# A one-layer language tower on one core: the order of evacuation, statistics and prologue work in a slot schedule

## The chip, the cores and the metric

The kernel runs on one core of a Trainium2 chip. The metric is the device time of the whole program in microseconds (us). The engines are TensorE (PE; its weight loads are shown apart as PEld), VectorE (DVE), ScalarE (ACT), GpSimd (POOL) and SyncE (SP), each with its own queue that runs in program order.

## The reference

```
probs = softmax(table[168, 512], axis=1);  h = probs[x]              # x: int [4, 1024]
a = layernorm(h)
q, k, v = a @ Wq.T, a @ Wk.T, a @ Wv.T                               # 16 heads of 32
h = h + (softmax(causal(q k' / sqrt(32))) @ v) @ Wp.T
s = mean(|Wf|);  W3 = clip(round(Wf / (s + 1e-10)), -1, 1) * s
out = h + layernorm(h) @ W3.T + bias                                 # float32 [4, 1024, 512]
```

There are only 168 different tokens. So a query's attention can be worked out over the 168 token ids, each weighted by how often it has occurred so far in the sequence.

## The kernel before

The prologue computes, for the 168 ids, the scores of every id against every id for the 16 heads (`by_id`, stored to memory in four quads of heads, and whole as `score_rows`), the running counts of each id (`lcount`, their logarithm, made by 16 calls of `count(e)` on TensorE and `take_log(e)` on ScalarE), and the values laid out in blocks (`v_blk`). The counts use two banks in turn: `count(e)` waits for the logarithm of `e - 2`. Two power-of-two scales come from the largest magnitudes of `wp` and of the values: VectorE writes `amax` (128 partitions), GpSimd takes the maximum over the partitions (`gmax`, line 301), and `scale_up` works out `up`, `v_one` and `down` from it. `v_one` goes into `v_blk`, so the first `attend` waits for it. GpSimd's fetch of the last quad of rows stands in its queue behind that maximum.

The main part handles 32 tiles of 128 queries in *slots*. Each tile starts 6 slots after the one before it. In slot n of tile 0 (add 6t for tile t) this is done:

- Slots 0 to 5: VectorE adds the counts' logarithm to the gathered score rows and takes the maximum (L595; 3 heads a slot, 1 in slot 5), and ScalarE takes the exponential (L401).
- Slots 3 to 8: TensorE turns 4 blocks of the result (`transpose`, L805; 1 block in slot 8), ScalarE copies them to `WT` (L394).
- Slots 4 to 9: TensorE multiplies 4 blocks with `v_blk` (`attend`, L828; 1 block in slot 9). Heads 0 to 8 sum up in bank `av[0]`, complete after slot 6 (block `SPLIT` = 11); heads 9 to 15 in `av[1]`, complete after slot 9.
- `O_AT`: VectorE divides each half by its denominator and so evacuates the bank (L623, L626). The next tile's first block may not write `av[0]` before (L819), nor its block 11 `av[1]` (L821).
- `OT_AT`: TensorE turns the tile's output (`turn`, L838), ScalarE keeps its high half (L419), VectorE its low half in `OL_AT` (L633). `H_AT`: 12 passes of the output projection (L853) in three slots.
- `N_AT`: VectorE forms the residual `h2` (L643). `ST_AT`: its statistics (L649 to L654), while GpSimd adds the bias (L324) and takes the reciprocal root (L328). `XN_AT`, `XT_AT`, `XL_AT`: normalise (L661), turn (L838), high part (L423) and low part (L667). `Y_AT`: 8 passes with the ternary weights (L853). `OUT_AT`: the sum that is stored (L675).

Within a slot TensorE runs its transposes, then four steps of one `attend` block and a quarter of the passes each, and last the turns. VectorE runs the L595 work first, then the rest in the order of the list. `FIX_AT` adds two VectorE instructions over the counts (L491, L494) in slots 20, 32, 44, 56, 68 and 80, and slots 17 to 20 prepare the ternary weights. Counted modulo 6, a slot holds:

| slot mod 6 | TensorE, beside transposes and attends | VectorE, beside L595 |
|---|---|---|
| 0 | 4 Y passes, output turn | N |
| 1 | 4 Y passes | OL, statistics |
| 2 | 4 H passes (1 transpose block) | XN, OUT |
| 3 | normalised turn (1 attend block) | O first half |
| 4 | 4 H passes | O second half, XL |
| 5 | 4 H passes | none (1 head of L595) |

## Time and profile before

| | us |
|---|---|
| median of 3 runs | 487.39 (486.85 to 488.47) |
| the profiled execution | 488.66 |
| its span, first to last instruction | 486.9 |

The granted clock of TensorE was 0.939 of full speed on average. The span can be read in three stretches: the prologue with the first tiles (to about 96 us), 28 tiles that repeat, and the last slots (from about 459 us), in which no L595 work is left. A row of the timeline gives start and length in us, the instruction with its line, and in brackets how long the engine had been idle and what ended the wait. TensorE's lengths overlap, so its pace is read from starts.

### The profile page before, as it was taken

Reading aid. Unit: us, or ns where it says so; the run is one execution under the profiler, and the core shown is the slowest. Engines: PE = TensorE matmul, PEld = TensorE weight load, DVE = VectorE, ACT = ScalarE, POOL = GpSimd, SP = SyncE. Lnnn points to the kernel's source line nnn. Section 1 sums busy time; section 2 is a strip of 40 time slices with the busy share of each in tenths; the row PEclk is TensorE's granted clock in tenths of the full one; section 3 lists DMA queues with packets and bytes.
Section 4 is the critical chain, followed back from the end, with each engine's and each line's share of the span. In section 5 each row is a group of like instructions: output and inputs, shape, how many; then the busy total and the mean of one; then the engine's idle time right before and its main releaser. Section 6 shows DMA issues by size and latency. Waiting matters only on the chain.

```text
span 486.9 us, 10085 instructions
## 1 busy us (share of the span) xinstructions
PE 426.6 (88%) x3223; PEld 378.2 (78%) x3223; DVE 398.3 (82%) x1526; ACT 322.8 (66%) x820; POOL 141.5 (29%) x157
## 2 busy tenths in 40 slices
PE   2997999798989989898999999999999999999984
PEld 1776998787879878787888888888888888888841
DVE  5744768899986999998789999999999899999663
ACT  5463876577765777675677777777777777777610
POOL 3042201333332323332333333333333333332221
PEclk9997558899997999997999999999999999999996
DMA  7668533434342444444144444445444444451121
GB/s 279 242 199 287 187 115 114 135 125 159 109 141 97 159 157 158 156 158 157 50 155 135 151 150 156 154 153 158 157 158 157 157 159 157 157 157 45 44 65 43
DMA packets 16285, 71.28 MB, mean 146 GB/s; under 512 B 1842, under 2 KB 1874, under 8 KB 12226
## 3 DMA queue, kind: packets, MB, share of 16 engines
q0 software_dynamic: 7520, 52.43, 34.0%
q1 hardware_dynamic: 8714, 18.21, 10.3%
q8 instruction: 26, 0.43, 0.3%
q14 instruction: 25, 0.20, 0.1%
HBM read 58.29 MB, written 12.35 MB: 145 GB/s over the span
## 4 chain that ended last, share of the span: by engine, by line
PE 52%; DVE 30%; issue 11%; ACT 5%; DMA 1%; POOL 0%; DVEq 0%; POOLq 0%; SPq 0%
PE av L828 18%; PE tl L853 18%; DVE rows L595 10%; PE ring L805 8%; DVE parts L633 4%; DVE st L649 4%; ACT parts L419 4%; PE tl L838 3%; DVE wk L626 3%; PE av L716 2%; DVE wv L675 2%; DVE mv L651 1%; DVE nb L595 1%; DVE wk L661 1%; ACT rows L401 1%
## 5 line engine op out<-in xcount | busy, mean ns | idle before, releaser
L828 PEld LDWEIGHTS av<-v_blk,WT 128*128 128x128 f32 x1408 | 243.4, 203 | 50.4 <-issue 34.9
L828 PE MATMUL av<-v_blk,WT 128*128 128x66 f32 (+1 forms) x1408 | 235.5, 259 | 29.0 <-DVE wk L626 29.0
L853 PE MATMUL tl<-packed,parts 128*128 128x512 f16 x640 | 243.6, 391 | 2.8 <-DVE parts L667 1.4
L401 ACT ACTIVATE rows<-rows,nb 128x168 f32<-128x168 f32 x512 | 188.2, 429 | 63.4 <-DVE nb L595 63.4
L595 DVE CUSTOM_DVE_ANT_0 rows<-rows,lcount,neg_one 128x168 f32<-128x168 f32 x512 | 200.7, 442 | 0.5 <-issue 0.3
L394 ACT COPY WT<-ring 128x512 f32<-128x512 f32 x192 | 101.6, 529 | 44.7 <-PE ring L805 44.4
L805 PE MATMUL ring<-ident,rows 128*128 128x128 f32 x672 | 112.5, 287 | 3.3 <-ACT rows L401 3.3
L853 PEld LDWEIGHTS tl<-packed,parts 128*128 128x128 f16 x640 | 102.1, 160 | 8.9 <-DVE parts L667 2.3
L805 PEld LDWEIGHTS ring<-ident,rows 128*128 128x128 f32 x672 | 86.7, 149 | 14.1 <-ACT rows L401 4.2
L324 POOL TENSOR_TENSOR wq<-wv,bias_b 128x512 f32<-128x512 f32 x32 | 43.1, 1346 | 182.7 <-DVE wv L643 172.8
L838 PE MATMUL tl<-ident,wk 128*128 128x128 f32 x256 | 40.7, 283 | 10.7 <-DVE wk L661 10.7
L328 POOL TENSOR_TENSOR rstd<-vs,neg_half 128x1 f32<-128x1 f32 x32 | 21.9, 684 | 83.5 <-DVE vs L654 83.5
L643 DVE SCALAR_TENSOR_TENSOR wv<-tl,down,wq 128x512 f32<-128x512 f32 x32 | 24.0, 751 | 24.6 <-PE tl L853 24.5
L838 PEld LDWEIGHTS tl<-ident,wk 128*128 128x128 f32 x256 | 32.0, 151 | 14.9 <-DVE wk L661 12.5
L595 DVE DVE_READ_ACCUMULATOR2_ANT nb<- 128x1 f32 x512 | 41.7, 81 | 0.0
L633 DVE TENSOR_TENSOR parts<-tl,parts 128x512 f16<-128x512 f32 x32 | 22.1, 691 | 21.6 <-ACT parts L419 21.6
L288 POOL DMA_INDIRECT wq<-probs_by_id,ids_col x32 | 34.0, 1063 | 13.1 <-DMA probs_by_id<-probs 7.2
L283 POOL DMA_INDIRECT rows<-score_rows,ids_col x30 | 29.9, 996 | 22.8 <-PE ring L805 13.1
L419 ACT CAST parts<-tl 128x512 f16<-128x512 f32 x32 | 18.8, 586 | 21.8 <-PE tl L838 21.8
L626 DVE TENSOR_TENSOR wk<-av,rden 128x288 f32<-128x288 f32 x64 | 27.2, 425 | 2.2
L675 DVE SCALAR_TENSOR_TENSOR wv<-tl,thr,wq 128x512 f32<-128x512 f32 x32 | 23.8, 744 | 3.7 <-PE tl L853 3.7
L423 ACT CAST parts<-tl 128x512 f16<-128x512 f32 x32 | 18.1, 565 | 10.8 <-PE tl L838 10.8
(112 smaller groups left out, 242.0 us busy)
## 6 DMA issues: line engine op xcount, KB each, us to landing
out<-wv SPq DMA_DIRECT2D x32, 256.0 KB, 3.1
quad_rows<-by_id SPq DMA_DIRECT2D x4, 441.0 KB
score_rows<-by_id SPq DMA_DIRECT2D x1, 1764.0 KB
wk<-wk_t SPq DMA_DIRECT2D x1, 1024.0 KB, 6.3
wq<-wq_t SPq DMA_DIRECT2D x1, 1024.0 KB, 8.5
wv<-wv_t SPq DMA_DIRECT2D x1, 1024.0 KB, 10.7
wp<-wp_t SPq DMA_DIRECT2D x1, 1024.0 KB, 12.8
wf<-wf_t SPq DMA_DIRECT2D x1, 1024.0 KB, 14.3
```

The lines of the kernel that those rows point to most:

```text
L288: nc.gpsimd.indirect_dma_start(prow[:, t % 2, :], None, probs_dram[:, :], bass.IndirectOffsetOnAxis(ids_col[:, t:t + 1].bitcast(U32), 0)). ...
L324: nc.gpsimd.tensor_tensor(h2b[:, t % 2, :], h2[:, t % 2, :], bias_b[:], ALU.add).then_inc(s_h2b, 1)
L394: nc.scalar.copy(WT[:, m % NWT, 0:nblk, :], ring[m % NRING][:, 0:nblk * P].rearrange("p (a i) -> p a i", i=P)).then_inc(s_ring_out, 1)
L401: ex = nc.scalar.activation(w, w, ACT.Exp, bias=nb[:, n % 4, a:a + 1], scale=-1.0)
L419: nc.scalar.copy(o_hi[:, t % 2], tl[t % NTL][:].rearrange("p (c i) -> p c i", c=KC)).then_inc(s_ohi, 1)
L595: mx = nc.vector.tensor_tensor_reduce(w, w, lcount[:, t // TPB, t % TPB, :], neg_one[:, 0:1], BIG, ALU.add, ALU.min, nb[:, n % 4, a:a + 1])
L626: nc.vector.tensor_tensor(o32[:, s, HD * h0:HD * h1].rearrange("p (h d) -> p h d", d=HD), a[:, :, 0:HD], rden[:, s, h0:h1].unsqueeze(2).to ...
L633: nc.vector.tensor_tensor(o_lo[:, t % 2], tl[t % NTL][:].rearrange("p (c i) -> p c i", c=KC), o_hi[:, t % 2], ALU.subtract).then_inc(s_olo, 1)
L805: mm = nc.tensor.transpose(ring[m % NRING][:, step * P:step * P + P], rows[:, t % NROW, k * P:k * P + P], ident[:])
L828: mm = nc.tensor.matmul(av[b][:, at:at + V1 * (1 + two)], WT[:, m % NWT, step, :], v_blk[:, k // UB, k % UB, :, :].rearrange("p s d -> p ( ...
L838: mm = nc.tensor.transpose(tl[t % NTL][:, c * P:c * P + P], src[:, t % 2, c * P:c * P + P], ident[:])
L853: mm = nc.tensor.matmul(tl[t % NTL][:], a[:, s, c, :], b[:, c, :], start=(i == 0), stop=(i == len(passes) - 1))
```

## The change

The first half of a tile's output is evacuated in slot 7 instead of 9; the second stays in slot 10. The turn of the output moves from slot 12 to 11, OL from 13 to 12, the H passes from 14, 16, 17 to 13, 15, 16, the residual from 18 to 17. The statistics, and GpSimd's addition and root, move from slot 19 into the residual's slot 17. XN moves from 20 to 19; XT and XL stay in 21 and 22; the Y passes move from 24, 25 to 23, 24 and OUT from 26 to 25. Modulo 6:

| slot mod 6 | TensorE, beside transposes and attends | VectorE, beside L595 |
|---|---|---|
| 0 | 4 Y passes | OL |
| 1 | 4 H passes | O first half, XN, OUT |
| 2 | none (1 transpose block) | none |
| 3 | 4 H passes, normalised turn (1 attend block) | none |
| 4 | 4 H passes | O second half, XL |
| 5 | 4 Y passes, output turn | N, statistics (1 head of L595) |

In the prologue the counts 6 to 15 come in pairs between other products. The maximum over partitions leaves GpSimd: VectorE reduces `amax` to `pmax`, TensorE turns it to two rows, VectorE reduces each row and spreads it over 128 columns, and a product with the identity brings it back to all partitions. `scale_up` moves from slot 1 to slot 3, each part of `v_blk` beside it a slot later or in the same slot, and the first `attend` waits for 8 parts of `v_blk` instead of 5.

```diff
     LT, LA = 3, 4
-    O_AT = (LA + UNITS - 1, LA + UNITS)
-    OT_AT = O_AT[1] + 2
+    O_AT = (LA + SPLIT // UB + 1, LA + UNITS)
+    OT_AT = O_AT[1] + 1
     OL_AT = OT_AT + 1
     H_AT = {OL_AT + 1: range(0, 4), OL_AT + 3: range(4, 8), OL_AT + 4: range(8, 12)}
     N_AT = OL_AT + 5
-    ST_AT = N_AT + 1
-    XN_AT = ST_AT + 1
-    XT_AT = XN_AT + 1
+    XN_AT = N_AT + 2
+    XT_AT = XN_AT + 2
     XL_AT = XT_AT + 1
-    Y_AT = {XL_AT + 2: range(0, 4), XL_AT + 3: range(4, 8)}
-    B_AT = ST_AT
-    OUT_AT = XL_AT + 4
+    Y_AT = {XL_AT + 1: range(0, 4), XL_AT + 2: range(4, 8)}
+    OUT_AT = XL_AT + 3
...
@@ -296,10 +293,6 @@
 
             pool.wait_ge(s_idcol, 2)
             for q in range(QUADS):
-                if q == QUADS - 1:
-                    pool.wait_ge(s_amax, 4)
-                    nc.gpsimd.partition_all_reduce(gmax[:].rearrange("p a b -> p (a b)"),
-                                                   amax[:].rearrange("p a b -> p (a b)"), P, ABSMAX).then_inc(s_gmax, 1)
                 pool.wait_ge(s_quad[q], 16)
...
-                if (t := tile_at(n, B_AT)) is not None:
+                if (t := tile_at(n, N_AT)) is not None:
                     pool.wait_ge(s_h2, t + 1)
                     wait(pool, s_out, t - 1)
                     nc.gpsimd.tensor_tensor(h2b[:, t % 2, :], h2[:, t % 2, :], bias_b[:], ALU.add).then_inc(s_h2b, 1)
-                if (t := tile_at(n, ST_AT)) is not None:
...
@@ -369,15 +361,15 @@
             keep_k(0)
             keep_k(1)
             keep_scores(0)
-            for e in (6, 7, 8):
+            for e in range(6, 10):
                 take_log(e)
             keep_k(2)
             keep_scores(1)
-            for e in (9, 10, 11):
+            for e in range(10, 14):
                 take_log(e)
             keep_k(3)
             keep_scores(2)
-            for e in (12, 13, 14, 15):
+            for e in range(14, 16):
                 take_log(e)
 
...
@@ -519,11 +511,21 @@
                     nc.vector.tensor_reduce(amax[:, 1, r:r + 1], v_t[:, 2 * r:2 * r + 2, 0:T], AX.XY, ALU.max,
                                             apply_absolute_value=True).then_inc(s_amax, 1)
 
+            def reach_of_partition():
+                dve.wait_ge(s_amax, 4)
+                nc.vector.tensor_reduce(pmax[:], amax[:], AX.X, ALU.max).then_inc(s_pmax, 1)
+
+            def reach_of_all():
+
+                across = tl[0][0:2, 0:P]
+                dve.wait_ge(s_pmaxt, 1)
+                nc.vector.tensor_reduce(kmax[:], across, AX.X, ALU.max).then_inc(s_kmax, 1)
+                dve.wait_ge(s_kmax, 1)
+                nc.vector.tensor_scalar(kmax_row[:], across, kmax[:, 0:1], None, ALU.max).then_inc(s_row, 1)
+
             def scale_up():
-                dve.wait_ge(s_gmax, 1)
-                nc.vector.tensor_reduce(kmax[:], gmax[:], AX.X, ALU.max).then_inc(s_kmax, 1)
-                dve.wait_ge(s_kmax, 1)
-                nc.vector.tensor_scalar(kmag[:], kmax[:], 1e-18, None, ALU.max).then_inc(s_kmax, 1)
+                dve.wait_ge(s_kmax_ps, 1)
+                nc.vector.tensor_scalar(kmag[:], tl[0][:, P:P + 2], 1e-18, None, ALU.max).then_inc(s_kmax, 1)
...
@@ -600,12 +602,17 @@
                     keep_scores(3)
                 if n == 1:
                     reach_of_v()
+                    reach_of_partition()
+                if n == 2:
+                    make_v_blocks(0)
+                    reach_of_all()
+                if n == 3:
+                    make_v_blocks(1)
                     scale_up()
                     make_ones()
-                    make_v_blocks(0)
-                if n in (2, 3):
-                    make_v_blocks(n - 1)
                 if n == 4:
+                    make_v_blocks(2)
+                if n == 5:
                     normalize_probs()
                 if n in FIX_AT:
...
-
-                if (t := tile_at(n, ST_AT)) is not None:
-                    s = t % 2
                     dve.wait_ge(s_h2, t + 1)
                     nc.vector.bn_stats(st[:, s, :], h2[:, s, :]).then_inc(s_st, 1)
...
@@ -754,22 +758,35 @@
             queries(0)
             keys(1)
             score_quad(0)
-            for e in (6, 7, 8):
-                count(e)
+            count(6)
+            count(7)
             queries(1)
+            count(8)
+            count(9)
             keys(2)
             score_quad(1)
-            for e in (9, 10, 11):
-                count(e)
+            count(10)
+            count(11)
             queries(2)
+            count(12)
+            count(13)
             keys(3)
             score_quad(2)
-            for e in (12, 13, 14, 15):
-                count(e)
+            count(14)
+            count(15)
             queries(3)
             values(0)
             score_quad(3)
             values(1)
+
+            def spread_reach(step):
+                if step == 0:
+                    pe.wait_ge(s_pmax, 1)
+                    nc.tensor.transpose(tl[0][0:2, 0:P], pmax[:], ident[:]).then_inc(s_pmaxt, 1)
+                else:
+                    pe.wait_ge(s_row, 1)
+                    nc.tensor.matmul(tl[0][:, P:P + 2], kmax_row[:], ident[0:2, 0:2], start=True, stop=True,
+                                     skip_group_check=True).then_inc(s_kmax_ps, 1)
 
...
@@ -814,7 +831,7 @@
                 if step == 0:
                     pe.wait_ge(s_ring_out, m + 1)
                     if t == 0:
-                        pe.wait_ge(s_vblk, 3 * (u // 2) + 5)
+                        pe.wait_ge(s_vblk, 8 if u < 4 else 11)
                 if k == 0:
                     wait(pe, s_o, 2 * t - 1)
                 if k == SPLIT:
@@ -858,6 +875,8 @@
                 if n == LA:
                     for r in range(3):
                         place_values(r)
+                        if r:
+                            spread_reach(r - 1)
                 if (u := unit_at(n, LT)) is not None:
                     for step in range(STEPS):
                         transpose(*u, step)
```

## Rows read from the trace of the kernel before

**Rows 1.** The page: busy time of each engine, and TensorE's granted clock in 40 slices

```profile
PE 426.6 (88%) x3223; PEld 378.2 (78%) x3223; DVE 398.3 (82%) x1526; ACT 322.8 (66%) x820; POOL 141.5 (29%) x157
...
PEclk9997558899997999997999999999999999999996
```

**Rows 2.** Who waited for whom, whole span: us in total, times, longest

```profile
PE av L828 <- DVE wk L626: 29.0, 28, 1.2
...
PE tl L838 <- DVE wk L661: 10.7, 8, 2.8
...
PE tl L691 <- ACT lcount L343: 2.2, 3, 0.7
```

**Rows 3.** Timeline of TensorE, steady stretch: start, us, instructions, idle before

```profile
292.59 0.38 PE L828 MATMUL av<-v_blk,WT 128*128 128x33 f32 x2 [1.00 <-DVE wk L626]
...
298.28 0.60 PE L838 MATMUL tl<-ident,wk 128*128 128x128 f32 x4
...
298.72 0.60 PE L805 MATMUL ring<-ident,rows 128*128 128x128 f32 x4
...
300.67 0.27 PE L805 MATMUL ring<-ident,rows 128*128 128x128 f32 x1
...
303.40 0.66 PE L805 MATMUL ring<-ident,rows 128*128 128x128 f32 x4
...
305.06 0.38 PE L828 MATMUL av<-v_blk,WT 128*128 128x33 f32 x2 [1.00 <-DVE wk L626]
```

**Rows 4.** Timeline of VectorE, then of GpSimd, same stretch

```profile
296.33 0.75 DVE L643 SCALAR_TENSOR_TENSOR wv<-tl,down,wq 128x512 f32<-128x512 f32 x1 [0.56 <-PE tl L853]
...
297.31 1.40 DVE L595 CUSTOM_DVE_ANT_0 rows<-rows,lcount,neg_one 128x168 f32<-128x168 f32 x1
...
299.54 0.69 DVE L633 TENSOR_TENSOR parts<-tl,parts 128x512 f16<-128x512 f32 x1 [0.50 <-ACT parts L419]
...
297.17 1.34 POOL L324 TENSOR_TENSOR wq<-wv,bias_b 128x512 f32<-128x512 f32 x1 [5.16 <-DVE wv L643]
```

**Rows 5.** Timeline of the first tile's addition on GpSimd, and VectorE's statistics beside it

```profile
83.82 1.65 POOL L324 TENSOR_TENSOR wq<-wv,bias_b 128x512 f32<-128x512 f32 x1 [9.98 <-issue]
...
84.86 0.68 DVE L649 BATCH_NORM_STATS2 st<-wv 128x6 f32<-128x512 f32 x1
```

**Rows 6.** Timeline of ScalarE: the high part of a tile's turned output

```profile
98.75 0.59 ACT L419 CAST parts<-tl 128x512 f16<-128x512 f32 x1 [0.58 <-PE tl L838]
...
193.06 0.59 ACT L419 CAST parts<-tl 128x512 f16<-128x512 f32 x1 [0.58 <-PE tl L838]
...
206.84 0.59 ACT L419 CAST parts<-tl 128x512 f16<-128x512 f32 x1 [0.58 <-PE tl L838]
...
236.22 0.59 ACT L419 CAST parts<-tl 128x512 f16<-128x512 f32 x1 [0.58 <-PE tl L838]
...
461.17 0.59 ACT L419 CAST parts<-tl 128x512 f16<-128x512 f32 x1 [1.56 <-PE tl L838]
```

**Rows 7.** Timeline of TensorE with the clock fallen

```profile
226.77 0.60 PE L828 MATMUL av<-v_blk,WT 128*128 128x33 f32 x2 [1.22 <-DVE wk L626]
```

**Rows 8.** Timeline of TensorE: attends, and passes, that follow one another directly

```profile
82.89 1.00 PE L828 MATMUL av<-v_blk,WT 128*128 128x33 f32 x8
...
83.73 0.28 PE L805 MATMUL ring<-ident,rows 128*128 128x128 f32 x1
...
465.32 2.96 PE L853 MATMUL tl<-packed,parts 128*128 128x512 f16 x12
...
468.11 0.60 PE L838 MATMUL tl<-ident,wk 128*128 128x128 f32 x4
```

**Rows 9.** Timeline of the first 50 us: TensorE, then VectorE

```profile
42.62 2.32 PE L788 MATMUL tl<-ident,v_t 128*128 128x32 f32 x10
...
47.62 1.12 PE L805 MATMUL ring<-ident,rows 128*128 128x128 f32 x4 [2.68 <-ACT rows L401]
...
43.42 0.16 DVE L524 TENSOR_REDUCE kmax<-gmax 128x2 f32<-128x4 f32 x1 [4.65 <-POOL gmax L301]
```

More of the change, by code:

```diff
@@ L12 @@
 U32 = mybir.dt.uint32
-ABSMAX = bass.bass_isa.ReduceOp.absmax
 RADD = bass.bass_isa.ReduceOp.add
@@ L135, in lm_tower_kernel @@
         amax = sb("amax", [P, 2, 2], F32)
-        gmax = sb("gmax", [P, 2, 2], F32)
-        kmax = sb("kmax", [P, 2], F32)
+        pmax = sb("pmax", [P, 2], F32)
+        kmax = sb("kmax", [2, 1], F32)
+        kmax_row = sb("kmax_row", [2, P], F32)
         kmag = sb("kmag", [P, 2], F32)
@@ L192, in lm_tower_kernel @@
         s_quad = [sem(f"quad_stored{q}") for q in range(QUADS)]
-        s_amax, s_gmax, s_kmax, s_up, s_one, s_downs, s_down = (
-            sem(n) for n in ("amax_set", "gmax_set", "kmax_set", "up_set", "one_set", "downs_set", "down_set"))
+        s_amax, s_pmax, s_pmaxt, s_row, s_kmax_ps, s_kmax, s_up, s_one, s_downs, s_down = (
+            sem(n) for n in ("amax_set", "pmax_set", "pmaxT_psum", "row_set", "kmax_psum", "kmax_set", "up_set", "one_set", "downs_set", "down_set"))
         s_vb_ps, s_vblk = sem("vblk_psum"), sem("vblk_set")
@@ L257, in _ @@
             nc.gpsimd.memset(neg_one[:], -1.0).then_inc(s_const, 1)
-            nc.gpsimd.memset(amax[:], 0.0).then_inc(s_const, 1)
             nc.gpsimd.memset(second[:], 1.0).then_inc(s_const, 1)
@@ L261, in _ @@
                            allow_small_or_imprecise_dtypes=True).then_inc(s_const, 1)
-            pool.wait_ge(s_const, 10)
+            pool.wait_ge(s_const, 9)
             nc.gpsimd.affine_select(out=ident[:], in_=ident[:], compare_op=ALU.not_equal, fill=1.0, base=0,
@@ L433, in _ @@
             nc.vector.tensor_copy(ids_col[:], ring[0][:, 0:NT]).then_inc(s_idcol, 1)
-            dve.wait_ge(s_const, 10)
+            dve.wait_ge(s_const, 9)
             dve.wait_ge(s_idcol, 1)
```

## The prediction, made before the change was run

> **What bounds the kernel now.** The page comes first [rows 1]. TensorE is busy for 88% of the span and VectorE for 82%, so neither bounds it alone, and nearly every tenth after the first tiles is a 9 or an 8. The page's clock line shows a stretch of 5 near the start and two single dips to 7 later. The waits, sorted by their sum, are read next [rows 2]: TensorE waits 28 times, about once a tile, for the evacuation of a first half (L626), 29.0 us in all. It waits 8 more times, 10.7 us, for XN. Then one tile of the steady stretch, start by start [rows 3]. The first attend of a tile starts at 292.59 and the next tile's at 305.06: the period is 12.47 us. The transposes of the second one's slot start at 303.40. Four transposes take 0.44 us (298.28 to 298.72), so the attend could have started at 303.84 and started at 305.06: 1.22 us lost a tile. (The row says 1.00, as the modelled ends run over.)
>
> VectorE in the same tile [rows 4] is no free engine either: it waits 0.56 us for the H passes before N and 0.50 us for ScalarE before OL. So it is occupied for 12.47 - 1.06 = 11.41 us of a tile. The loop that sets 12.47 us runs through both: the turn at the end of slot 12, ScalarE's high part, OL, statistics, the L595 work of three slots with XN and OUT, the first half's evacuation, then TensorE's attend of the next tile, and on to the next turn. TensorE needs that evacuation in slot 10 and gets it from slot 9, behind all of slots 7 and 8; the end of this wait is the end of L626 [rows 3]. Bank `av[0]` has in fact been complete since slot 6.
>
> Over 28 tiles the high part of the output goes from 98.75 to 461.17 [rows 6]: 362.42 us, which is 28 x 12.47 = 349.16 and 13.26 more. A tile with the two `FIX_AT` instructions takes 13.78 us (193.06 to 206.84), 1.31 more than a plain one. The next two tiles, one plain and one with a fix, take 29.38 us (to 236.22), which is 3.13 more than 12.47 + 13.78. In the second of them the attends took 0.60 us after a wait where 0.38 is usual [rows 3, 7]: the granted clock had fallen to 1.2 GHz, behind waits of 1.22 us here and about 1 us for XN just before. Five fixes and two falls are 5 x 1.31 + 2 x 3.13 = 12.8 of the 13.26.
>
> **The change in the repeating tiles.** The first half is evacuated in slot 7. Its bank is complete when TensorE ends slot 6, and VectorE first has its own 0.95 us of L595 there (3 heads), and the next tile wants the bank three slots later. The 1.22 us wait goes. What is late next? TensorE's own work: 12.47 - 1.22 = 11.25 us.
>
> The slots' new contents cost a little. In slot 2 modulo 6 four attend blocks have no passes between them: 0.84 us (82.89 to 83.73) [rows 8]. A full slot takes 1.95 us (298.72 to 300.67) [rows 3]; without its transposes (0.44) and its four passes at their own pace (12 in 2.79 us, 465.32 to 468.11, so 0.93) the attends in it cost 0.58. Breaking up one such pairing costs up to 0.26 us: 11.51. The restart after the wait and the seam between an attend and a turn fall away and give something back. Between 11.25 and 11.51 I take 11.4 us a tile.
>
> Does VectorE keep up? Its 11.41 us hold one L595 instruction of 1.40 us, where 0.39 is usual, 0.14 us into GpSimd's addition (297.17 to 298.51) [rows 4]. That is 1.01 us of standing still. Now the statistics come right behind N, beside the addition. In the first tile they already stood beside it, at 84.86 inside 83.82 to 85.47, and took 0.68 us as always [rows 5]. They and their two followers take about 1.05 us, so L595 begins when the addition has 0.2 us left. VectorE needs 11.41 - 0.8 = 10.6 us, below 11.4.
>
> By the Trainium skill, "SBUF — State Buffer", section "SBUF: two separate sides", a VectorE instruction with two SBUF inputs, or in a two-port mode, and a GpSimd one that reads SBUF lock each other out for the whole instruction. The 1.40 us row agrees, for L595 reads two. If the statistics were in a two-port mode, the rule would speak against this change: they would stand still as in the first rival below.
>
> The tighter hand-overs, counted from the end of TensorE's slot 5 (modulo 6) as 0, with slots of 2.15, 1.95, 0.95, 1.9, 1.95 and 2.4 us put together from the same pieces: OL starts at 0.65, after ScalarE's 0.59 us, and ends at 1.3; the H pass that needs it comes at 2.15 (slot 0) + 0.44 + 0.14 = 2.7. XL has one slot before the Y passes where it had two: the normalised turn ends at about 7.0, XL is done at 7.0 + 0.65 + 0.7 = 8.4, and the first Y pass comes a slot (1.95) and 0.58 later, at 9.5. The output turn (10.9) needs the second half's evacuation of the slot before, about 7.4. Each has over 1 us to spare. GpSimd's queue moves with the statistics: addition, root and the fetch of a later tile's probabilities now come two slots earlier, still ahead of the next row fetch, which then waits only for TensorE's last transposes of a tile, and its rows are wanted 8 slots later. At 29% GpSimd, and at 66% ScalarE, have the room [rows 1]. The five fixes (1.36 us of VectorE) meet 0.8 us of its spare time and these reserves, so I cost them at nothing; without that cover they cost 5 x 0.6 = 3 us. The falls of the clock followed doubled waits, so with neither wait they go too.
>
> So 28 tiles take 28 x 11.4 = 319.2 us in place of 362.4: 43.2 us less.
>
> **The change in the prologue.** The counts stop waiting for a logarithm: three waits, 2.2 us [rows 2]. With the empty seam after each I take 2.6 us, and all later work starts that much sooner. Next, the maximum. VectorE waits 4.65 us for GpSimd, to 43.42; TensorE has placed all values at 44.94 (42.62 + 2.32) and then waits 2.68 us for exponentials, held up behind VectorE, to 47.62. Its first attend begins after the four transposes, at 48.7 [rows 9]. After the change the values are placed at 42.3; the two small products add 0.3 to 0.6; `scale_up` needs seven small instructions of some 0.15, 1.0 us, and `make_ones` 0.3. The first attend begins at about 44.2: 4.5 us sooner. The new steps have no rows. Their bounds are nothing at all (all hidden behind the placement) and the 4.65 us of the wait they replace; I take 0.3 to 0.6 of it, as the small VectorE reduction is 0.16. VectorE's three instructions for the stored probabilities move from slot 4 to 5; their fetch is wanted only at N of tile 0, 12 slots on. The last quad's rows are fetched sooner too, no longer behind the maximum. If what GpSimd spends those 4.65 us on is the first use of such a maximum, it now falls on the sum for the ternary scale some 15 us later, where only the next row fetches stand behind it.
>
> Up to the third tile the 4.5 us are kept, and part of the longest wait for XN (2.8 us) [rows 2] goes, since the first evacuation, statistics and XN leave the slots in which the ternary weights are prepared less crowded; I take 1.1 of it. The bounds are 3 and 7.3. The last slots keep their serial chain and lose about one slot of turning and casting: 0.9 us.
>
> **Sum.** 486.9 - 5.6 - 43.2 - 0.9 = 437.2, and the 1.76 us around the span make 439.0 us. The profiled run of before is 1.27 above the median, less than the sum is sure to; I leave it at 439.0.
>
> **Rivals.**
>
> *TensorE's own pace sets the tiles* (0.66). The forecast. 11.2 to 11.6 us a tile give 433 to 445; with 3 us of the prologue either way about 431 to 448.
>
> *Statistics held by the addition, or VectorE the bound for another reason* (0.2). If they stand still for what is left of it, 1.3 us, VectorE needs 10.6 + 1.1 = 11.7, and with the fixes on top and one more hand-over missed 12.0: 28 x (0.3 to 0.6) = 8 to 17 us more, 447 to 456. For it: VectorE at 82% and the 1.40 us row. Against: the 0.68 us row.
>
> *The wait moves* (0.09). The loop closes at the same length elsewhere, in the one-slot hand-over of XL to the Y passes or of O1 to the turn. Then only half or none of the 1.22 us is gained: 456 to 482. Against it: the reserves of over 1 us worked out above.
>
> *The evacuation was not what held it* (0.02): no tile gains; only the prologue: about 481.
>
> *Slower: the clock falls in every tile* (0.03). Slot 2 now has only attends and one transpose, and a fall costs 3.13 us a tile by row. It decides from (487.4 - 439.0) / 3.13 = 15 or 16 of 28 tiles on; at all of them it gives 439.0 + 87.6 = 527. For it: the page's clock line stays at 5 from the 5th to the 6th slice, while TensorE is at 9 [rows 1]. Its cause, whatever it is, could return. Against: in the steady stretch the clock stayed up through waits of 1.2 us.
>
> **How the numbers follow.** The first two cases hold 0.86. The range 431 to 460 takes in both and leaves about 0.16 out, with misjudged sizes in it; the likeliest case alone is 431 to 448. About 0.3% is what a measurement of this kernel can tell from no change. Faster: all but the last case, 0.96. Within 0.3%: 0.01. Slower: 0.03.
>
> **What would show it.** Right: the wait of the attend for L626 is gone; first attends of tiles are 11.3 to 11.5 us apart; no L595 of 1.40 us; statistics of 0.68 us; the first attend near 44; no dips of the clock after 100 us. Wrong: statistics of over 1.5 us, TensorE waiting for L667, or a granted clock of 0.9 in the steady stretch.

## The result, and the profile after

The changed kernel takes 447.04 us (median of 4 runs, 445.15 to 448.52) against 487.44 (486.85 to 488.47): a ratio of 0.917, with a 95% interval of 0.913 to 0.921. The profiled execution took 446.99 us with a span of 445.2, so 1.8 us lie around it, as before. The forecast was 439.0 in a range of 431 to 460. Here and below, ratios and their intervals leave out executions over 1.5% longer than the kernel's fastest; medians do not.

The page of the changed kernel:

```profile
PE 415.6 (93%) x3226; PEld 367.5 (83%) x3226; DVE 375.4 (84%) x1528; ACT 319.7 (72%) x820; POOL 134.0 (30%) x155
...
PEclk9999555999999999999999999999999999999998
```

TensorE has gone from 88% to 93% busy, and VectorE from 82% to 84% of a shorter span [rows 1]. The two late dips of the clock are gone, but the stretch of 5 is a slice longer; the 7 ahead of it and the two 8s behind it are 9s now, and between 28 and 104 us both kernels spend about 38 us at the low clock. The waits of the changed kernel, in us in total, times, longest:

```profile
DVE rows L597 <- DMA rows<-quad_rows,ids_col: 9.3, 3, 7.3
...
PE tl L788 <- DVE kmax_row L524: 5.0, 1, 5.0
...
PE tl L855 <- DVE wk L665: 1.2, 1, 1.2
```

The wait of the attend for L626, 28 times and 29.0 us [rows 2], has no row any more. The wait for XN has fallen from 10.7 us to 1.2. Two waits are new, and both lie in the prologue: VectorE for rows of the quads, 7.3 us at once, and behind it TensorE for the spread maximum.

TensorE in the steady stretch (start, us, instructions), from a tile's output turn to the next tile's same slot:

```profile
293.84 0.60 PE L855 MATMUL tl<-ident,wk 128*128 128x128 f32 x4
...
294.27 0.60 PE L822 MATMUL ring<-ident,rows 128*128 128x128 f32 x4
...
298.49 1.00 PE L845 MATMUL av<-v_blk,WT 128*128 128x33 f32 x8
...
299.33 0.61 PE L822 MATMUL ring<-ident,rows 128*128 128x128 f32 x4
...
305.56 0.60 PE L822 MATMUL ring<-ident,rows 128*128 128x128 f32 x4
```

The period is 305.56 - 294.27 = 11.29 us where it was 12.47 [rows 3], and no row has a wait. The four attends without passes take 0.84 us (298.49 to 299.33), as read before the change [rows 8].

VectorE, and then GpSimd's addition, in the same stretch:

```profile
291.19 0.69 DVE L671 TENSOR_TENSOR parts<-tl,parts 128x512 f16<-128x512 f32 x1 [0.65 <-ACT parts L415]
...
292.10 0.75 DVE L650 SCALAR_TENSOR_TENSOR wv<-tl,down,wq 128x512 f32<-128x512 f32 x1
...
292.88 0.70 DVE L653 BATCH_NORM_STATS2 st<-wv 128x6 f32<-128x512 f32 x1
...
293.98 0.41 DVE L597 CUSTOM_DVE_ANT_0 rows<-rows,lcount,neg_one 128x168 f32<-128x168 f32 x1
...
292.94 1.27 POOL L317 TENSOR_TENSOR wq<-wv,bias_b 128x512 f32<-128x512 f32 x1 [4.33 <-DVE wv L650]
```

The statistics take 0.70 us beside the addition (292.94 to 294.21), and the first L595 behind them 0.41. The 1.40 us instruction [rows 4] is gone. VectorE waits 0.65 us for XL's cast, not for N.

ScalarE's high part of the turned output:

```profile
99.29 0.58 ACT L411 CAST parts<-tl 128x512 f16<-128x512 f32 x1 [0.53 <-PE tl L855]
...
180.28 0.58 ACT L411 CAST parts<-tl 128x512 f16<-128x512 f32 x1 [0.67 <-PE tl L855]
...
192.23 0.58 ACT L411 CAST parts<-tl 128x512 f16<-128x512 f32 x1 [0.52 <-PE tl L855]
...
203.51 0.58 ACT L411 CAST parts<-tl 128x512 f16<-128x512 f32 x1 [0.65 <-PE tl L855]
...
418.63 0.58 ACT L411 CAST parts<-tl 128x512 f16<-128x512 f32 x1 [1.03 <-PE tl L855]
```

28 tiles go from 99.29 to 418.63, in 319.34 us. They took 362.42 [rows 6]. A tile with `FIX_AT` takes 11.95 us (180.28 to 192.23), the one after it 11.28.

The prologue: GpSimd's fetch of the third quad's rows, the store of all score rows by SyncE, VectorE's wait, TensorE's product that spreads the maximum, its first attend, its first H pass and the slot in which its clock rose, and GpSimd's sum for the ternary scale:

```profile
33.27 0.94 POOL L290 DMA_INDIRECT rows<-quad_rows,ids_col  x1 [2.40 <-DMA quad_rows<-by_id]
...
33.19 0.41 SPq L238 DMA_DIRECT2D score_rows<-by_id  x1
...
45.36 0.39 DVE L597 CUSTOM_DVE_ANT_0 rows<-rows,lcount,neg_one 128x168 f32<-128x168 f32 x1 [7.35 <-DMA rows<-quad_rows,ids_col]
...
47.04 0.58 PE L788 MATMUL tl<-ident,kmax_row 2*128 2x2 f32 x2 [4.95 <-DVE kmax_row L524]
...
49.89 1.95 PE L845 MATMUL av<-v_blk,WT 128*128 128x33 f32 x8 [1.21 <-DVE v_blk L545]
...
72.21 0.61 PE L870 MATMUL tl<-packed,parts 128*128 128x512 f16 x1
...
79.52 0.81 PE L822 MATMUL ring<-ident,rows 128*128 128x128 f32 x4
...
64.24 0.44 POOL L307 PARTITION_ALL_REDUCE wsum<-wabs  x1 [6.39 <-PE ring L822]
```

The first attend comes at 49.89 us. It came at 48.7 before [rows 9], and 44.2 was forecast. The fetch issued at 33.27 lands only at 45.36, 12 us later; the store of 1764 KB was issued 0.08 us ahead of it. The maximum over partitions that left GpSimd had, as it seems, also paid for the first use of such an instruction: now the sum waits 6.39 us, from 57.85 to 64.24, where it did not wait before, and VectorE reads it only at 78.91.

Put together, with the start of slot 24 (95.96 before, 99.09 after) and of slot 192 (458.38 and 418.43): the start is 3.1 us longer, the 28 tiles 43.1 us shorter, the end 1.8 us shorter (28.5 to 26.8). 3.1 - 43.1 - 1.8 = -41.8, the difference of the spans (-41.7) but for rounding. The new order does more work by a given slot, since the turn comes in slot 11 and not 12. Counted from cast to cast of the turned output instead, as the prediction counted its 28 tiles, the start is only 0.5 us longer (98.75 to 99.29), and the end 0.8 us longer (25.73 to 26.57).

### The profile page after: what moved, and what is told of

Its sections match the earlier page's. It is cut to its first block, busy times and chain, and to the rows that moved or that the text cites. A ratio compares the mean times of both kernels' runs of the same rounds, so it can differ in the third digit from the quotient of the medians.

```text
span 445.2 us, 10091 instructions
## 1 busy us (share of the span) xinstructions
PE 415.6 (93%) x3226; PEld 367.5 (83%) x3226; DVE 375.4 (84%) x1528; ACT 319.7 (72%) x820; POOL 134.0 (30%) x155
## 3 DMA queue, kind: packets, MB, share of 16 engines
q1 hardware_dynamic: 8714, 18.21, 11.7%
## 4 chain that ended last, share of the span: by engine, by line
PE 64%; DVE 18%; issue 7%; ACT 5%; DMA 5%; POOL 0%; DVEq 0%; POOLq 0%; SPq 0%; ACTq 0%
PE av L845 22%; PE tl L870 21%; PE ring L822 12%; DVE rows L597 7%; PE tl L855 4%; DMA rows<-quad_rows,ids_col 3%; ACT rows L393 2%; PE av L720 2%; ACT parts L415 2%; DVE wv L679 1%; DVE st L653 1%; DVE wv L650 1%; DVE parts L640 1%; DMA quad_rows<-by_id 1%; ACT WT L386 1%
## 5 line engine op out<-in xcount | busy, mean ns | idle before, releaser
L845 PEld LDWEIGHTS av<-v_blk,WT 128*128 128x128 f32 x1408 | 227.1, 200 | 17.0 <-ACT WT L386 3.2
L870 PE MATMUL tl<-packed,parts 128*128 128x512 f16 x640 | 226.2, 386 | 4.0 <-DVE parts L671 2.5
L845 PE MATMUL av<-v_blk,WT 128*128 128x66 f32 (+1 forms) x1408 | 221.8, 259 | 3.0 <-ACT WT L386 1.8
L597 DVE CUSTOM_DVE_ANT_0 rows<-rows,lcount,neg_one 128x168 f32<-128x168 f32 x512 | 172.2, 388 | 9.3 <-DMA rows<-quad_rows,ids_col 9.3
L822 PE MATMUL ring<-ident,rows 128*128 128x128 f32 x672 | 110.7, 283 | 4.5 <-ACT rows L393 4.5
L870 PEld LDWEIGHTS tl<-packed,parts 128*128 128x128 f16 x640 | 93.0, 149 | 17.6 <-DVE parts L671 3.7
L317 POOL TENSOR_TENSOR wq<-wv,bias_b 128x512 f32<-128x512 f32 x32 | 40.5, 1267 | 166.2 <-DVE wv L650 156.5
L855 PE MATMUL tl<-ident,wk 128*128 128x128 f32 x256 | 38.9, 275 | 1.2 <-DVE wk L665 1.2
L671 DVE TENSOR_TENSOR parts<-tl,parts 128x512 f16<-128x512 f32 x32 | 22.1, 692 | 19.7 <-ACT parts L415 18.9
L285 POOL DMA_INDIRECT wq<-probs_by_id,ids_col x32 | 32.2, 1006 | 14.2 <-DMA probs_by_id<-probs 8.3
L640 DVE TENSOR_TENSOR parts<-tl,parts 128x512 f16<-128x512 f32 x32 | 22.0, 686 | 4.0 <-ACT parts L411 3.2
```

The costliest lines, as they stand in the source:

```text
L285: nc.gpsimd.indirect_dma_start(prow[:, t % 2, :], None, probs_dram[:, :], bass.IndirectOffsetOnAxis(ids_col[:, t:t + 1].bitcast(U32), 0)). ...
L317: nc.gpsimd.tensor_tensor(h2b[:, t % 2, :], h2[:, t % 2, :], bias_b[:], ALU.add).then_inc(s_h2b, 1)
L597: mx = nc.vector.tensor_tensor_reduce(w, w, lcount[:, t // TPB, t % TPB, :], neg_one[:, 0:1], BIG, ALU.add, ALU.min, nb[:, n % 4, a:a + 1])
L822: mm = nc.tensor.transpose(ring[m % NRING][:, step * P:step * P + P], rows[:, t % NROW, k * P:k * P + P], ident[:])
L845: mm = nc.tensor.matmul(av[b][:, at:at + V1 * (1 + two)], WT[:, m % NWT, step, :], v_blk[:, k // UB, k % UB, :, :].rearrange("p s d -> p ( ...
L855: mm = nc.tensor.transpose(tl[t % NTL][:, c * P:c * P + P], src[:, t % 2, c * P:c * P + P], ident[:])
```

## The experiments

Each kernel ran on one chip together with runs of the kernel before. The kernel before had medians of 486.3 us in the first four runs' group, 488.6 in the second and 490.7 in the third, so the ratio to it is given. Experiments 1, 2 and the first and last of 4 are the first group, 3 and 5 the second, the middle one of 4 and 6 and 7 the third. Between groups a time and a ratio can point to different answers; where they do, it is said. The changed kernel itself ran in none of the three groups, but beside runs of the kernel before with a median of 487.4.

**1. Is the late evacuation what set 12.47 us?** First it alone is moved in the kernel before:

```diff
-    O_AT = (LA + UNITS - 1, LA + UNITS)
+    O_AT = (LA + SPLIT // UB + 1, LA + UNITS)
```

> The kernel before with one edit: the first half is evacuated in slot 7 instead of 9. Theory (the loop through the late evacuation set the 12.47 us a tile): the attend's wait for it is gone, a tile takes 11.4 to 11.7 us because VectorE, which still stands still beside GpSimd's addition, needs 11.41, and the run about 455 to 460 us. Rival (the other moves are what opened the loop): a tile stays above 12.2 us and the run above 478.

Measured: 466.67 us (466.11 to 467.14), ratio 0.960 (0.954 to 0.967). Two VectorE rows, then two of ScalarE's high part:

```profile
341.92 0.75 DVE L643 SCALAR_TENSOR_TENSOR wv<-tl,down,wq 128x512 f32<-128x512 f32 x1 [0.38 <-PE tl L853]
...
342.90 1.40 DVE L595 CUSTOM_DVE_ANT_0 rows<-rows,lcount,neg_one 128x168 f32<-128x168 f32 x1
...
344.51 0.58 ACT L419 CAST parts<-tl 128x512 f16<-128x512 f32 x1 [0.58 <-PE tl L838]
...
356.43 0.58 ACT L419 CAST parts<-tl 128x512 f16<-128x512 f32 x1 [0.58 <-PE tl L838]
```

The attend's wait is gone, and a tile takes 11.92 us. That is more than the theory's 11.4 to 11.7 and less than the rival's 12.2, and the time lies between theirs too: a gain of 0.55 us a tile, about half of what the change gave. L595 still stands still for a microsecond, and tiles with `FIX_AT` take 13.24.

**2. The reverse: all of the change but this.** The same line is put back in the changed kernel.

> The changed kernel with the first half evacuated in slot 9 as before. Theory A (the evacuation's slot is what matters): the attend waits for it again and the run goes to 465 or more. Theory B (with the turn, OL and the passes a slot earlier the loop from the turn to the evacuation and back is only about 9.9 us long, so a late evacuation costs nothing): 11.3 us a tile and 446 to 449 us.

Measured: 447.31 us (440.99 to 449.69), ratio 0.913 (0.903 to 0.924). The division of the first half by VectorE, then two high parts of ScalarE, 11.29 us apart:

```profile
302.61 0.46 DVE L633 TENSOR_TENSOR wk<-av,rden 128x288 f32<-128x288 f32 x1
...
308.48 0.58 ACT L411 CAST parts<-tl 128x512 f16<-128x512 f32 x1 [1.03 <-PE tl L855]
...
319.77 0.58 ACT L411 CAST parts<-tl 128x512 f16<-128x512 f32 x1 [1.03 <-PE tl L855]
```

Theory B holds. In the repeating tiles the late evacuation costs nothing when turn, OL and passes come a slot sooner, and a tile with `FIX_AT` takes 11.51 us and not 11.95, as VectorE's slot 1 (modulo 6), just ahead of the fix's slot 2, is less crowded. So the evacuation opened the loop in the first kernel, but it is not needed in the second: either edit is enough to take the attend's wait away.

**3. What are the statistics beside the addition worth?** In the changed kernel they, GpSimd's addition and its root go to a slot of their own, as before (the second piece is GpSimd's, the third VectorE's, ahead of the statistics):

```diff
+    ST_AT = N_AT + 1
...
-                if (t := tile_at(n, N_AT)) is not None:
+                if (t := tile_at(n, ST_AT)) is not None:
...
+                if (t := tile_at(n, ST_AT)) is not None:
+                    s = t % 2
```

> The changed kernel, but the statistics, GpSimd's addition and its root one slot behind the residual, as before (slot 18; the root is then ready just ahead of XN in slot 19). Theory (one L595 a tile again stands still for 1 us beside the addition, so VectorE needs 11.4 us and not 10.6): a L595 of 1.4 us is back, a tile takes 11.5 to 11.9 us, the run 453 to 463. Rival (TensorE sets the pace and VectorE's 0.8 us were spare): 11.3 us a tile and 446 to 449.

Measured: 468.34 us (466.15 to 470.45), ratio 0.961 (0.954 to 0.969). A tile takes 12.09 us, or 12.89 with `FIX_AT`. A start of TensorE, the L595 instruction beside the addition, and the wait in total:

```profile
302.43 0.66 PE L826 MATMUL ring<-ident,rows 128*128 128x128 f32 x4 [0.51 <-ACT rows L394]
...
306.23 1.39 DVE L598 CUSTOM_DVE_ANT_0 rows<-rows,lcount,neg_one 128x168 f32<-128x168 f32 x1
...
PE ring L826 <- ACT rows L394: 18.9, 32, 1.8
```

TensorE now waits for exponentials once a tile, 32 times. VectorE is 1.0 us slower a tile by this one instruction, and its lateness reaches TensorE through ScalarE. It is not the bound alone: it still waits 0.66 us a tile for the cast before XL. With the statistics apart a plain tile gains 12.47 - 12.09 = 0.38 us, with them beside the addition 1.18: their place carries 28 x 0.8 = 22 of the 43.1 us.

By the Trainium skill, "SBUF — State Buffer", section "SBUF: two separate sides", the loser of the shared pair of ports blocks for the whole instruction of the other. The rows agree: 1.39 to 1.40 us where the addition runs, 0.39 elsewhere, and the statistics with their one SBUF input are not held (0.70).

**4. What did the prologue do?** The new slots with the whole old prologue: the diff's parts on counts and maximum are taken back.

```diff
-            for e in range(6, 10):
+            for e in (6, 7, 8):
                 take_log(e)
...
-                dve.wait_ge(s_kmax_ps, 1)
+                dve.wait_ge(s_gmax, 1)
+                nc.vector.tensor_reduce(kmax[:], gmax[:], AX.X, ALU.max).then_inc(s_kmax, 1)
...
+                if q == QUADS - 1:
+                    pool.wait_ge(s_amax, 4)
+                    nc.gpsimd.partition_all_reduce(gmax..., amax..., P, ABSMAX).then_inc(s_gmax, 1)
```

> The slots of the changed kernel with the whole prologue of the kernel before (counts in threes, maximum by GpSimd). Theory (the new prologue gained nothing, its first attend is at 49.9 us where the old one's was at 48.7): 444 to 447 us, first attend near 48.7. Rival (the prologue gained the 4.5 us that were forecast and something later lost them): about 451 us.

Measured: 442.01 us (441.48 to 444.52), ratio 0.910 (0.904 to 0.916); first attend at 47.94 us. That is 2 us below the theory's 444 to 447. It is not slower than the changed kernel, and its interval overlaps the changed kernel's. The 4.5 us were not there to be lost later: the rival falls.

Then only the second and third hunk of this diff, so the counts in pairs with GpSimd's maximum:

> The changed slots with the counts in pairs and the old maximum by GpSimd: between the changed kernel and the run with the whole old prologue. Theory (the earlier stores of the quads only meet busy DMA engines, so the counts gain TensorE's 2 us and no first attend): first attend at 47 to 49 us, run within 1.5 us of the old prologue's 442.0. Rival (the counts gain, and the maximum over partitions by TensorE loses it): first attend near 46, run 439 to 440.

Measured: 442.73 us (437.72 to 445.91), ratio 0.899 (0.893 to 0.904); first attend at 47.27. VectorE's two waits, then the first attend:

```profile
41.75 0.16 DVE L521 TENSOR_REDUCE kmax<-gmax 128x2 f32<-128x4 f32 x1 [3.27 <-POOL gmax L299]
...
44.79 0.39 DVE L592 CUSTOM_DVE_ANT_0 rows<-rows,lcount,neg_one 128x168 f32<-128x168 f32 x1 [0.33 <-DMA rows<-quad_rows,ids_col]
...
47.27 1.81 PE L826 MATMUL av<-v_blk,WT 128*128 128x33 f32 x8
```

The third quad lands late here too (its longest landing is 12.4 us), at 44.79. But VectorE has worked out the scales before that, from 41.75, while the rows were under way; the wait that remains is 0.33 us. In the changed kernel the reduction, the spread and `scale_up` stand in slots 2 and 3, behind the L595 work that waits for these rows: 7.35 us of wait, and then 4.5 us of chain (45.36 to 49.89). The two run one after the other where they ran side by side.

What this costs in the whole run is less clear. By its time (442.73 against 442.01 with the old counts) the counts in pairs gained nothing, as the theory said. By its ratio (0.899 against 0.910, and 0.917 for the changed kernel) they gained, and the maximum by TensorE lost it, as the rival said. The first attend at 47.27 is where the theory had it. The profiled executions lie closer together than either: the third tile's high part comes at 98.18 us here, at 98.59 with the old prologue and at 99.29 in the changed kernel. So of the 2.6 us between the first attends (47.27 and 49.89) 1.1 are left by then.

Last the store of all score rows is held back:

```diff
+            for q in range(QUADS):
+                for t in range(QUAD_TILES):
+                    sp.wait_ge(s_quad_in[t][q], 16)
             sp.dma_start(score_rows..., by_id[:]).then_inc(s_sdram, 16)
```

> The changed kernel, but the 1764 KB store of all score rows is issued only when the eight fetches of quad rows have landed. Theory (that store, issued beside the fetch of the third quad, stretches its landing to 12 us, and VectorE waits 7.35 us for it): the fetch lands in 4 to 6 us, the wait of 7.35 falls under 2, the first attend comes at 44 to 46, and the run takes 441 to 443 us. Rival (later stretches take up the gain): first attend as early, run still above 445.

Measured: 443.80 us (438.72 to 444.81), ratio 0.911 (0.902 to 0.919). TensorE's transposes and value placement, VectorE's wait for the turned maximum, and the first attend:

```profile
37.55 0.66 PE L825 MATMUL ring<-ident,rows 128*128 128x128 f32 x4 [3.02 <-ACT rows L396]
...
38.05 6.70 PE L808 MATMUL av<-ident,v_t 128*128 128x32 f32 x38
...
45.00 0.28 DVE L525 TENSOR_REDUCE kmax<-tl 2x1 f32<-2x128 f32 x1 [3.67 <-PE tl L788]
...
48.88 1.95 PE L848 MATMUL av<-v_blk,WT 128*128 128x33 f32 x8 [0.39 <-DVE v_blk L548]
```

The landings are 4.0 to 6.7 us, and the wait of 7.35 is gone (0.17 at this place): the store was what stretched it. The first attend, however, is at 48.88 and not at 44 to 46. In this run VectorE waited 2.3 us for the second quad, TensorE idled 3.02 us before 37.55, its clock fell at about 39.6, and the placement took 6.5 us where it took 4.2 in the changed kernel. Half of the expectation held; the other half met the clock.

**5. What a slot of attends alone costs, and the clock.** The H passes of the changed kernel in neighbouring slots:

```diff
-    H_AT = {OL_AT + 1: range(0, 4), OL_AT + 3: range(4, 8), OL_AT + 4: range(8, 12)}
+    H_AT = {OL_AT + 1: range(0, 4), OL_AT + 2: range(4, 8), OL_AT + 4: range(8, 12)}
```

> The changed kernel with the 12 H passes in slots 13, 14 and 16 instead of 13, 15 and 16, so that no slot has attends alone. Theory: four attends interleaved with passes again save 0.1 to 0.2 us a tile (11.29 to 11.1 or 11.2), 3 to 5 us in the run, and in the first tile passes in neighbouring slots let the clock rise some 3 us sooner, 1 to 2 us: 441 to 444 us. Rival (VectorE cannot be faster than 11.29): 446 to 448.

Measured: 440.52 us (438.75 to 441.33), ratio 0.903 (0.898 to 0.909), better than the changed kernel. Two high parts, 11.14 us apart:

```profile
302.55 0.59 ACT L411 CAST parts<-tl 128x512 f16<-128x512 f32 x1 [0.53 <-PE tl L855]
...
313.69 0.59 ACT L411 CAST parts<-tl 128x512 f16<-128x512 f32 x1 [0.53 <-PE tl L855]
```

A plain tile gains 0.14 us. The 28 tiles together take 316.50 us where they took 319.34, so 2.8 us less, as a tile with `FIX_AT` takes 12.03 and not 11.95. From the 31st tile's high part to the end it takes 1.9 us less (24.65 and 26.57), but most of that is not the edit's: the three kernels of experiment 4, with the changed kernel's last slots, take 24.8 to 24.9. The last eight passes ran at the low clock in the changed kernel (3.58 us) and at the high one in these (1.90). The clock also rose near 70 us instead of 79.6. TensorE around that rise:

```profile
69.43 1.50 PE L845 MATMUL av<-v_blk,WT 128*128 128x33 f32 x10
...
70.76 0.63 PE L822 MATMUL ring<-ident,rows 128*128 128x128 f32 x4
...
71.38 0.38 PE L870 MATMUL tl<-packed,parts 128*128 128x512 f16 x1
```

Ten attends take 2.18 us at the low clock and 1.20 at the high one, so the clock rose within this row, ahead of the first H pass at 71.38. The new slots of the H passes cannot be its cause, against what the expectation said. In experiment 3 and in the late store of experiment 4, whose H passes stand in the changed kernel's slots, it rose near 74: the moment differs from execution to execution.

Whether the clock can be raised sooner on purpose is tried next. In the base below TensorE gets products that nobody reads; their sums go to a free bank:

```diff
+                if LA < n <= OL_AT:
+                    for k in range(4):
+                        nc.tensor.matmul(tl[1][:, 0:2 * T]..., tri[:], oh[:, 0:2, k, :], start=True, stop=True,
+                                         skip_group_check=True)
```

The base is the kernel with the old prologue (experiment 4) with the one line of experiment 2, new slots with the evacuation in slot 9:

> The changed slots with the old prologue, and the first half evacuated in slot 9. The two earlier runs say that each part alone does not hurt: the late evacuation cost nothing and made a tile with the two extra VectorE instructions 0.22 us longer instead of 0.66. Theory: their gains add, 439 to 441 us. Rival (both are noise between runs): 445 to 448.

Measured: 444.66 us (438.62 to 445.26), ratio 0.910 (0.902 to 0.917): no better than either part alone. The gains did not add, though `FIX_AT` tiles took 11.51 us as hoped: against the old prologue alone the 28 tiles took 2.1 us less (317.19 and 319.31), but the third tile's high part came 1.3 us later, and the end took 1.6 us more. With the products:

> The kernel of the run before in this list, and in slots 5 to 12, in which TensorE runs at 1.2 GHz, four float16 products a slot into a free bank that nobody reads. Theory (transposes and float32 attends alone leave the clock at 1.2 GHz though TensorE does not wait, and products of the projection's kind raise it): the clock rises in slot 6 or 7, each slot after it takes 1.9 us instead of 2.46, and the run is 5 to 8 us shorter than its base. Rival (the clock rises when it does for another reason): the products cost 0.56 us a slot or more at the low clock and the run is 5 to 9 us longer.

Measured: 437.18 us (434.60 to 440.69), ratio 0.896 (0.891 to 0.901), 7.5 us less than its base (4.6 between the two profiled executions, 4.5 of them before the third tile's high part). The mean granted clock was 0.976 to 0.984 in its five executions and 0.950 to 0.961 in the base's five. TensorE's rows of slots 5 and 6:

```profile
51.32 1.33 PE L860 MATMUL tl<-oh,tri 128*128 128x336 f16 x4
...
52.44 1.54 PE L822 MATMUL av<-v_blk,WT 128*128 128x33 f32 x8
...
53.82 0.60 PE L799 MATMUL ring<-ident,rows 128*128 128x128 f32 x4
...
54.26 0.73 PE L860 MATMUL tl<-oh,tri 128*128 128x336 f16 x4
```

Four transposes take 1.06 us at 50.47 and 0.60 at 53.82, behind the first of these products. In the base they did so only after the first H passes, near 78. Transposes and attends alone had kept TensorE busy there for 22 us (47.71 to 69.90) with the granted clock at 1.2 GHz, and the H passes between them ran at it for 8 us more. That the added products raise the clock sooner is shown. What about them does it, their type, their 336 columns or merely that there is more work, was not separated.

**6. VectorE in the first tiles.** The ternary weights are prepared earlier in the changed kernel:

```diff
-    WF_AT, HI_AT, WP_AT, TERN_AT = 3, 7, 9, 17
+    WF_AT, HI_AT, WP_AT, TERN_AT = 3, 7, 9, 13
```

> The changed kernel with the four preparations of the ternary weights in slots 13 to 16 instead of 17 to 20. Theory (in slots 17 to 23 VectorE is the bound and TensorE waits for exponentials and XN, while in slots 13 to 16 TensorE runs at 1.2 GHz and VectorE has room): 3 to 4 us less than the changed kernel, 443 to 444. Rival (slots 13 to 16 have no room, or GpSimd's sum comes too late for slot 13): 446 to 449.

Measured: 443.05 us (441.98 to 443.07), ratio 0.903 (0.900 to 0.905): less than the changed kernel, as the theory said. The size is 4.0 us by time and more by ratio. In the profiled executions the third tile's high part comes at 95.59 us, 3.7 sooner than in the changed kernel, and the 28 tiles behind it take the same 319.3.

**7. Together.** The `H_AT` line and the unread products, both as in experiment 5's diffs, in the changed kernel:

> The changed kernel with the H passes in slots 13, 14 and 16 and the unread float16 products in slots 5 to 12. Theory: the gains of the two runs add, 6.5 from the passes and 5 to 7 from the clock: 433 to 436 us, 11.15 us a tile. Rival (part of the gain of the passes was the earlier rise of the clock, which the products already give): 436 to 438.

Measured: 436.36 us (434.45 to 437.06), ratio 0.889 (0.886 to 0.892). The time is the rival's (436 to 438); by the ratio, which stands for 433.3 us beside the changed kernel's group, it would be the theory's (433 to 436). So this is not decided. The 28 tiles take 316.50 us, as with the `H_AT` line alone, and the third tile's high part comes at 91.87 us (97.55 with that line alone, 99.29 in the changed kernel). Now the line of experiment 6 (`TERN_AT` 13) and the late store of experiment 4 are added:

> The same with the ternary weights in slots 13 to 16 and the store of all score rows issued after the quads' fetches. Theory (both gains lie in stretches that the others leave alone): another 3 to 6 us, 428 to 432 us. Rival (the third tile's rows then come late, as the store ends at 53 us): no more than 1 us gained.

Measured: 434.32 us (431.69 to 436.23), ratio 0.885 (0.881 to 0.889): the fastest, but by 2.0 us, neither the theory's 3 to 6 nor the rival's 1 at most, and its interval overlaps the one before. First attend, the transposes behind the clock's rise, and the clock in slices:

```profile
46.40 1.94 PE L848 MATMUL av<-v_blk,WT 128*128 128x33 f32 x8 [0.38 <-DVE v_blk L548]
...
51.57 0.60 PE L825 MATMUL ring<-ident,rows 128*128 128x128 f32 x4
...
PEclk9997699999999999999999999999999999999999
```

## Why the prediction came out as it did

**The repeating tiles** carried it. The forecast was 319.2 us for 28 tiles, and 319.34 were measured. This sum hides two small misses that cancel. A plain tile takes 11.29 us, not 11.4: the seams that I left unpriced gave back more. The `FIX_AT` tiles were costed at nothing and take 0.66 us more, 3.3 us in five; the text had named 3 us as their price without cover. Experiment 2 shows what that cover lacked: VectorE's slot 1, into which the evacuation had moved. That the forecast was met to 0.1 us is luck; that it was met to 3 us is not.

**The cause of 12.47 us** was named rightly as a loop through both engines. But the prediction put its opening down to the evacuation, and the other moves open it as well (experiment 2). It treated VectorE's 11.41 us as a side condition. Experiments 1 and 3 show it as the second half of the gain: with either half missing, a tile takes 11.9 to 12.1 us.

**Statistics beside the addition**, 0.68 us by the rows of the first tile, took 0.70: right, and the first rival with it refuted.

**The clock**: no fall in the 28 tiles, as forecast, and its 6.3 us came back. The 6.3 us are what the profiled execution of the kernel before had lost. Others had mean clocks of 0.933 to 0.957 (492.5 to 483.3 us), so this share of the gain probably differs among them.

**The prologue** is the step that failed: "The first attend begins at about 44.2: 4.5 us sooner." It came 1.2 us later. The failing part is the fetch of the last quads, which the prediction passed over with the remark that rows are fetched sooner. VectorE's 4.65 us for GpSimd's maximum covered the landing of the third quad's rows. With the wait taken away, the landing stood there by itself, and became longer (12.2 us at most, 7.4 before), since the store of 1764 KB moved ahead of it: issued at 36.02 before, 1.9 us behind the fetch at 34.17, and at 33.19 after, 0.08 us ahead of the fetch at 33.27. That is the work of the counts in pairs, for with them alone the landing takes 12.4 us too (experiment 4). And the steps of the maximum were moved behind the very instruction that waits for it. The sum had priced each of these steps but not what they queue behind.

**Up to the third tile** 5.6 us less were forecast. From cast to cast 0.5 more were measured, so 6.1 of miss, and 5.7 of it were there at the first attend. Of the 1.1 us that were to come from less crowded slots, little can be seen: TensorE ran at 1.2 GHz to 79.6 us, though the first passes came at 72.21, and not to 76.3 as before, and experiment 6 shows that slots 17 to 23 were still crowded by the ternary weights (3.7 us). The end was forecast 0.9 us shorter and is 0.8 longer. With the clock up in the last eight passes, as in experiment 4's kernels, it is 0.8 to 0.9 shorter; but these passes had the low clock in the kernel before too (3.60 us), so that the size agrees there is luck. 6.1 + 0.1 + 1.7 = 7.9 is the miss of 8.0 between 437.2 and the span of 445.2, but for rounding. It leaves 447.04 at the upper edge of the likeliest case's 431 to 448.

## What to carry to other kernels

When a wait is removed, look up what else finished while it lasted; here a landing of up to 7.4 us hid behind 4.65 us of GpSimd, and stood alone at 12 us once the wait was gone and a large store was issued ahead of it. Place new steps ahead of the instruction that waits for data, not behind it. In a loop through two engines, count both engines' work without waits: here opening the loop was worth half, and taking one instruction out of the way of GpSimd's addition was worth the other half. And before an edit is credited with a rise of the clock, look whether the rise came behind the edited work: in experiment 5 it came ahead.

## What the runs showed of the hardware that was not expected

TensorE can be busy without a break and stay at the granted clock of 1.2 GHz: from the first attend to the first H pass, with float32 transposes and attends of 33 or 66 columns alone, for 24 us in the kernel before, 22 after and 22 in the base of experiment 5, and then for 4 to 8 us with float16 passes among them. With unread float16 products among them from slot 5 on, 2.4 GHz came some 24 us earlier (53.8 in place of near 78). But float32 work alone does not rule the rise out: in the kernel with the `H_AT` line it came near 70 us, ahead of any pass. The time spent at 1.2 GHz between 28 and 104 us was about 38 us in the kernels before and after, 17 with the products and 14 in the fastest kernel.

The first maximum or sum over partitions on GpSimd had idle time ahead of it, whichever instruction it was: 6.6 us in the kernel before (4.2 of them after its input was complete at 38.8), 6.4 after (all of them with its input complete), 5.7 to 7.7 in the other runs. The second one had none.
